# Reordering the first products of ten stages in a 12-stage fp32 transformer kernel on one core

**Profiler page.** The page is one execution under the profiler, slowest core; times in us unless marked ns, Lnnn a source line. Parts: engine busy times, 40 slices in busy tenths (PEclk is TensorE's granted clock), DMA queues, the critical chain, the costliest instruction groups (busy, mean ns, idle before and its releaser), DMA issues.

```text
span 2473.4 us, 36664 instructions
## 1 busy us (share of the span) xinstructions
PE 2367.2 (96%) x13799; PEld 1985.4 (80%) x13799; DVE 1530.7 (62%) x2538; ACT 1165.6 (47%) x2182; POOL 1080.5 (44%) x857
## 2 busy tenths in 40 slices
PE   9999999999998999999999999899889999999997
PEld 7899977887786769998788877788668999878884
DVE  6677745654225767775487765524754777457776
ACT  3566732443332346665344356434344666533433
POOL 2455522543444765553255306957211555324440
PEclk9999999999999999999999999999999999999999
DMA  8422221221333222213643253222133221423320
GB/s 284 157 92 93 77 86 38 66 63 39 90 97 135 94 79 69 72 66 137 205 136 107 88 168 113 71 89 89 38 150 108 70 83 53 155 86 105 97 84 18
DMA packets 87985, 244.09 MB, mean 99 GB/s; under 512 B 8867, under 2 KB 26275, under 8 KB 79504
## 3 DMA queue, kind: packets, MB, share of 16 engines
q1 hardware_dynamic: 75520, 186.82, 22.5%
q0 software_dynamic: 12304, 55.08, 6.6%
HBM read 211.43 MB, written 22.05 MB: 94 GB/s over the span
## 4 chain that ended last, share of the span: by engine, by line
PE 56%; DVE 23%; issue 9%; ACT 7%; POOL 5%; DMA 1%; ACTq 0%; SPq 0%; POOLq 0%; DVEq 0%
PE banks L805 12%; DVE arena L2437 9%; PE bank L805 8%; PE bank L1026 5%; PE banks L1484 5%; DVE arena_r L2544 5%; PE bank L1207 5%; ACT arena_r L1689 3%; PE bank L1509 3%; POOL arena L3226 2%; PE banks L1178 2%; ACT arena L1707 2%; PE banks L1022 2%; PE bank L1441 2%; PE banks L1193 2%
## 5 line engine op out<-in xcount | busy, mean ns | idle before, releaser
L3062 POOL TENSOR_TENSOR arena<-arena 128x1024 f32<-128x1024 f32 x192 | 364.2, 1897 | 420.8 <-DVE arena L2441 420.8
L805 PE MATMUL bank<-arena_r 128*128 128x256 f32 (+1 forms) x2747 | 444.5, 308 | 2.9 <-ACT arena_r L1689 2.6
L805 PEld LDWEIGHTS bank<-arena_r 128*128 128x128 f32 x2747 | 368.6, 189 | 23.5 <-issue 4.0
L1689 ACT ACTIVATE arena_r<-bank 128x512 fp32r<-128x512 f32 x448 | 264.0, 594 | 223.8 <-PE bank L988 169.6
L2544 DVE TENSOR_TENSOR arena_r<-bank,arena_r 128x512 fp32r<-128x512 f32 x384 | 263.4, 686 | 38.5 <-ACT arena_r L1689 37.8
L805 PE MATMUL banks<-arena_r,kv_r 128*128 128x512 f32 x768 | 256.1, 414 | 1.3 <-DVE arena L2497 1.3
L1707 ACT ACTIVATE arena<-banks,arena 128x1024 f32<-128x1024 f32 x192 | 214.4, 1117 | 76.9 <-DVE arena L2437 75.7
L1689 ACT ACTIVATE arena<-banks 128x512 f32<-128x512 f32 (+2 forms) x242 | 144.5, 601 | 215.5 <-PE banks L805 72.4
L2437 DVE TENSOR_REDUCE arena<-banks 128x1 f32<-128x1024 f32 x192 | 234.6, 1222 | 2.7 <-PE banks L805 1.0
L988 PE MATMUL bank<-const,arena 128*128 128x128 f32 x1536 | 229.6, 272 | 5.1 <-DVE kvT_r L2432 2.4
L805 PE MATMUL banks<-arena_r 128*128 128x512 f32 (+1 forms) x901 | 225.0, 393 | 7.9 <-DVE arena_r L2520 2.6
(11 more groups left out here) (337 smaller groups left out, 4513.8 us busy)
## 6 DMA issues: line engine op xcount, KB each, us to landing
arena_r<-kvx SPq DMA_DIRECT2D x32, 1024.0 KB, 5.0
kvx<-arena_r SPq DMA_DIRECT2D x8, 2048.0 KB, 6.3
wo<-in_o_a SPq DMA_DIRECT2D x64, 256.0 KB, 2.6
wq_pair<-in_o_x SPq DMA_DIRECT2D x48, 320.0 KB, 4.2
wq<-in_q_a SPq DMA_DIRECT2D x48, 256.0 KB, 2.7
wq_pair<-in_q_x SPq DMA_DIRECT2D x16, 704.0 KB, 4.0
wq_pair<-in_q_x SPq DMA_DIRECT2D x8, 1216.0 KB, 6.4
arena<-in_q_x SPq DMA_DIRECT2D x8, 1216.0 KB, 5.2
```

Source lines behind the costliest of these rows:

```text
L805: m = pe.matmul(out, w, a, start=start and n == 0, stop=stop and n == len(parts) - 1)
L1689: act.activation(out, in_, ACT.Copy).then_inc(sem(name), 1)
L3062: pool.tensor_tensor(probs[n % 4], probs[n % 4], xinv[n % 4].broadcast_to([P, LK]), ALU.mult).then_inc(sem("normed_x"), 1)
```

**Old kernel.**

| what | before |
|---|---|
| time, median of 3 runs (lowest to highest) | 2475.92 us (2474.38 to 2476.49) |
| profiled execution: its own time / its span | 2475.22 us / 2473.4 us |
| mean granted clock of TensorE | 0.988 of full speed |
| PE busy, PEld busy | 2367.2 us (96%), 1985.4 us (80%) |
| DVE, ACT, POOL busy | 1530.7 us (62%), 1165.6 us (47%), 1080.5 us (44%) |
| chain that ended last, by engine | PE 56%, DVE 23%, issue 9%, ACT 7%, POOL 5%, DMA 1% |
| DMA | 244.09 MB, mean 99 GB/s |

**Computes.**

```python
x = x + _L0_xattn_ref(_layernorm(x), ctx_512, ...)   # x0: like x1 below, without the rotation of q_big
x = x + _L0_attn_ref(_layernorm(x), ...)             # a0
x = x + _L0_ffn_ref(_layernorm(x), ...)              # f0
x = x + _L1_xattn_ref(_layernorm(x), ctx_512, ...)   # x1
x = x + _L1_attn_ref(_layernorm(x), ...)             # a1: c_q, c_kv = rmsnorm(x Wq_down), rmsnorm(x Wkv_down)
x = x + _L1_ffn_ref(_layernorm(x), ...)              # f1
...
# and so on: x2, a2, f2, x3, a3, f3

def _L1_xattn_ref(hidden_q, kv_c, Wq, w_kc_q, w_kc_kv, W_qr, W_kr, Wo):
    q_hk = (hidden_q @ Wq.T).reshape(Bv, Sv, H, K)
    q_big = jnp.einsum('bshk,hkq->bshq', q_hk, w_kc_q)
    q_big = _apply_rope(q_big, sin_q[None, :, None, :], cos_q[None, :, None, :])
    kv_r = _apply_rope(kv_c, sin_k[None], cos_k[None])
    q_r = jnp.einsum('bshq,hqr->bhsr', q_big, W_qr)
    k_r = jnp.einsum('bld,hdr->bhlr', kv_r, W_kr)
    scores = jnp.einsum('bhsr,bhlr->bhsl', q_r, k_r)
    ...
```

**Modification.**

1. `three`, called with `first`, computes the high parts' matmuls in two halves of 256 token columns, each behind two counts of `xn_hi`, and waits for `xn_lo` before the rest. Waits for all four counts ahead of it go away in a0, a2, a3, f0, f1 and in x1's first head; x0 and x3 use it for the first query; x2 keeps its waits ahead of it. `ffn` (f0, f1) now calls `three` too.
2. In x0 and x3 the first and second query come as `query(0), middle(1), query(1), narrow(1), whole(1)` in place of `middle(1), query(0), narrow(1), query(1), whole(1)`.
3. In x1 `rank_weights(0)` moves from ahead of the transposes to behind `head(0)`, on PE and on ACT.
4. In a1 the down projection goes tile by tile, each behind its own counts, the low product of a tile behind the high products of the next, and into banks 6 and 7 in place of 2 and 3.

```diff
--- before.py
+++ after.py
@@ -796,12 +796,19 @@
                 for t in range(TT):
                     pe.matmul(acc[t][:, :], zerob[:, 0:P], zerob[:, :], start=True, stop=False)
 
-            def three(out, parts, start=True, stop=True, first=None):
-
-
+            def three(out, parts, start=True, stop=True, first=None, highs=2 * KT):
+
+
+                if first:
+                    n0 = KT * before(first, "xsplit")
+                    for half in range(2):
+                        pe.wait_ge(sem("xn_hi"), n0 + 2 * half + 2)
+                        to = slice(256 * half, 256 * half + 256)
+                        for n, (w, a) in enumerate(parts[:highs]):
+                            pe.matmul(out[:, to], w, a[:, to], start=start and half == n == 0, stop=False)
+                    pe.wait_ge(sem("xn_lo"), n0 + KT)
+                    start, parts = False, parts[highs:]
                 for n, (w, a) in enumerate(parts):
-                    if first and n == 2 * KT:
-                        pe.wait_ge(sem("xn_lo"), KT * (before(first, "xsplit") + 1))
                     m = pe.matmul(out, w, a, start=start and n == 0, stop=stop and n == len(parts) - 1)
                 return m
 
@@ -854,8 +861,8 @@
                     if h >= 2:
                         pe.wait_ge(sem("ql_lo"), h0 + h - 1)
                     three(bank[6 + h % 2][:, :], [(w[h % 2][:, k * P:(k + 1) * P], a[:, k, :]) for w, a in
-                                                  ((wf_hi, xf_hi), (wf_hi, xf_lo), (wf_lo, xf_hi)) for k in range(KT)]
-                          ).then_inc(sem("ql_ready"), 1)
+                                                  ((wf_hi, xf_hi), (wf_lo, xf_hi), (wf_hi, xf_lo)) for k in range(KT)],
+                          first=None if h else st).then_inc(sem("ql_ready"), 1)
 
                 def first_context():
                     pe.wait_ge(sem("roped"), 2)
@@ -874,8 +881,12 @@
                 narrow(0)
                 whole(0)
                 norm_transposes(st)
-                pe.wait_ge(sem("xn_lo"), KT * (before(st, "xsplit") + 1))
-                for i in range(H // 2 - 1):
+                query(0)
+                middle(1)
+                query(1)
+                narrow(1)
+                whole(1)
+                for i in range(1, H // 2 - 1):
                     if st == "x0" and i == 1:
                         first_context()
                     middle(i + 1)
@@ -895,9 +906,7 @@
 
                 def head(h):
                     pe.wait_ge(sem("wq_lo"), H + h + 1)
-                    if h == 0:
-                        pe.wait_ge(sem("xn_hi"), KT * (before(st, "xsplit") + 1))
-                    else:
+                    if h:
                         pe.wait_ge(sem("qk_lo"), h)
                     three(bank[4][:, :], [(w[:, k * P:(k + 1) * P], a[:, k, :]) for w, a in
                                           ((wq1_hi, xr_hi), (wq1_lo, xr_hi), (wq1_hi, xf_lo)) for k in range(KT)],
@@ -932,9 +941,9 @@
                     three(bank[6 + h % 2][:, :], [(wr[h % 2][:, t * P:(t + 1) * P], y[h % 2][t]) for t in range(QT)]
                           ).then_inc(sem("ql_ready"), 1)
 
-                rank_weights(0)
                 norm_transposes(st)
                 head(0)
+                rank_weights(0)
                 for h in range(H):
                     big(h)
                     if h + 1 < H:
@@ -1106,12 +1115,19 @@
                     if st != "a1":
                         from_tokens(5, *chunk(0), first=st).then_inc(sem("latent_ready"), 1)
                         return
-                    parts = [chunk(0), chunk(1)]
-                    for t in range(TT):
-                        at_t = slice(t * P, (t + 1) * P)
-                        out = bank[2 + t // 2][:, (t % 2) * 256:(t % 2 + 1) * 256]
-                        m = three(out, [(a[:, k, at_t], parts[k // 2][i][:, k % 2 * 256:(k % 2 + 1) * 256])
-                                        for a, i in ((xa_hi, 0), (xf_lo, 0), (xa_hi, 1)) for k in range(KT)])
+                    parts, n0 = [chunk(0), chunk(1)], KT * before(st, "xsplit")
+
+                    def tile(t, part, name, which, start=False, stop=False):
+                        pe.wait_ge(sem(name), n0 + t + 1)
+                        return three(bank[6 + t // 2][:, (t % 2) * 256:(t % 2 + 1) * 256],
+                                     [(part[:, k, t * P:(t + 1) * P], parts[k // 2][i][:, k % 2 * 256:(k % 2 + 1) * 256])
+                                      for i in which for k in range(KT)], start=start, stop=stop)
+
+                    for t in range(TT + 1):
+                        if t < TT:
+                            tile(t, xa_hi, "xn_hi", (0, 1), start=t % 2 == 0)
+                        if t:
+                            m = tile(t - 1, xf_lo, "xn_lo", (0,), stop=t % 2 == 0)
                     m.then_inc(sem("latent_ready"), 1)
 
                 def turn_latent():
@@ -1210,10 +1226,6 @@
                             m.then_inc(sem("acc_ready"), 1)
                     m.then_inc(sem("out_done"), 1)
 
-                if st == "a1":
-                    pe.wait_ge(sem("xn_lo"), KT * (before(st, "xsplit") + 1))
-                else:
-                    pe.wait_ge(sem("xn_hi"), KT * (before(st, "xsplit") + 1))
                 latent()
                 rope(0)
                 if st == "a0":
@@ -1444,7 +1456,6 @@
                             m.then_inc(sem("acc_ready"), 1)
                     m.then_inc(sem("out_done"), 1)
 
-                pe.wait_ge(sem("xn_hi"), KT * (before("a2", "xsplit") + 1))
                 pe.wait_ge(sem("x_added"), TT * STAGES.index("a2"))
                 for g in range(G):
                     keys(g)
@@ -1474,22 +1485,17 @@
                     pe.wait_ge(sem(name + "_lo"), f0 + i + 1)
                     return [w_hi[w], w_lo[w]] if split else [w_hi[w]]
 
-                def product(b, parts, first=False):
+                def product(b, parts, first=None):
 
                     terms = [(p, xh) for p in parts] + [(parts[0], xl)]
-                    for n, (w, x_part) in enumerate(terms):
-                        if first and x_part is xl:
-                            pe.wait_ge(sem("xn_lo"), KT * (before(st, "xsplit") + 1))
-                        for k in range(KT):
-                            m = pe.matmul(bank[b][:, :], w[:, k * P:(k + 1) * P], x_part[:, k, :],
-                                          start=n == k == 0, stop=n == len(terms) - 1 and k == KT - 1)
-                    return m
+                    return three(bank[b], [(w[:, k * P:(k + 1) * P], x_part[:, k, :]) for w, x_part in terms for k in range(KT)],
+                                 first=first, highs=len(parts) * KT)
 
                 def gate(i, first=False):
                     parts = weight(0, "wg", i)
                     if not first:
                         pe.wait_ge(sem("silu_done"), f0 + i)
-                    product(0, parts, first).then_inc(sem("gate_ready"), 1)
+                    product(0, parts, st if first else None).then_inc(sem("gate_ready"), 1)
 
                 def up(i, first=False):
                     parts = weight(1, "wu", i)
@@ -1928,7 +1933,7 @@
                     if st == "a1":
                         for t in range(TT):
                             for w in range(2):
-                                src = bank[2 + t // 2][:, (t % 2) * 256 + w * P:(t % 2) * 256 + (w + 1) * P]
+                                src = bank[6 + t // 2][:, (t % 2) * 256 + w * P:(t % 2) * 256 + (w + 1) * P]
                                 act.activation(junk[:, 0:P], src, ACT.Square, accum_out=veps[:, 2 * t + w:2 * t + w + 1]
                                                ).then_inc(sem("squares"), 1)
                                 act.wait_ge(sem("squares"), 2 * t + w + 1)
@@ -2629,7 +2634,7 @@
                         for w in range(2):
                             dve.scalar_tensor_tensor(
                                 out=clat[:, t, w * P:(w + 1) * P],
-                                in0=bank[2 + t // 2][:, (t % 2) * 256 + w * P:(t % 2) * 256 + (w + 1) * P],
+                                in0=bank[6 + t // 2][:, (t % 2) * 256 + w * P:(t % 2) * 256 + (w + 1) * P],
                                 scalar=rstd[:, 2 * t + w:2 * t + w + 1], in1=row(("norm_q", "norm_kv")[w]),
                                 op0=ALU.mult, op1=ALU.mult).then_inc(sem("clat_done"), 1)
```

**Effect.** The kernel needs nearly the same time, 0.39% less.

The changed kernel takes 2466.18 us, the median of six runs (2458.93 to 2469.17), against 2475.76 us before: a ratio of 0.9961, with a 95% interval of 0.9951 to 0.9970. In a second comparison the same kernel took 2461.31 us against 2474.4 us: 0.9944 (0.9929 to 0.9959). The profiled execution of the first comparison is the slowest of its six, with a time of 2469.17 us beside its span.

A forecast was written before the change was run, and what follows sets the result against it. PE, the busiest engine, was taken to idle or do throw-away work in each stage's short serial start. Gains of about 12.5 us, less perhaps 1.5 us of returning waits, gave 11 us net: 2465 us, range 2459.5 to 2470.5.

The forecast's parts named there:

- x1's start: Start of x1: without late rank weights and throw-away matmuls ahead of the transposes, the first head starts 5.5 us earlier.
- The rival: x1's heads, x0's and x3's pairs paced by DVE, ACT or transfers: 2478 us; chances 0.07 the same, 0.03 slower.
- a1's wait: In a1, the change saves its 1.8 us.
- a0, a2 and a3: In these stages the 2.6 us for the high parts go away, less the halves' price: 1.8 us net.
- The halves: 16 matmuls of 256 columns take about 0.27 us more than the 2.08 of 8 with 512 columns.
- The step that was off: x0 and x3: the first query fills PE's 5.0 us wait for the low parts; 3.5 us net gain.
- a new bubble: x0 and x3: second pair's narrow product right before the whole one, ACT's copy between; about 0.5 us cost in each.
- f0 and f1: These two stages gain a few tenths of a us.
- The sum: All stages together gain about 12.5 us; 11 us net after waits that come back.
- waits on weights that POOL prepares: At the start of the self-attention stages, such waits give back perhaps 1.5 us.
- 0.2 us to pay in x2: x2 gains nothing from the change and only pays, 0.2 us.

**Why the prediction was right.**

The forecast was 2465 us, within 2459.5 to 2470.5, and the time was 2466.18 us against 2475.76 before; a second comparison gave 2461.31 us against 2474.4. The largest step and the direction were right for the reasons given. That the total came so close is partly luck: smaller steps were priced too high and too low, and one was misread.

- **The main cause is x1's start.** The forecast said that the first rank weights, which wait 3.03 us for their transfer, and the 24 throw-away matmuls behind them, 4.45 us, hold up the transposes, and that without them the first head starts 5.5 us earlier. It starts 5.64 us earlier, and x1 is 5.27 us shorter (444.53 to 439.26 us). With the rank weights moved alone x1 got 4.4 us and the kernel 3.4 us shorter (2472.48 against 2475.89 us); with them alone put back into the changed kernel x1 got 4.3 us longer, 443.55 against 439.21 us, and the kernel 3.9 us slower on the same chip. An earlier pair of the same two kernels, measured apart, showed no loss (2465.22 against 2466.18 us); over both pairs the medians are 2.5 us apart, so how much of the 4.3 us reaches the end of the kernel stays open. The last us of x1 comes from the token halves: the first head may now begin when two of the four tiles have their high parts, and before it waited 0.94 us for all four.
- **It passes through to the end of the stage.** The rival was that the heads are paced by other engines, so that an earlier start is given back. In five kernels whose first heads start between 5.29 and 10.93 us after the stage's first statistics, x1's length follows to within 0.5 us.
- **Why the filler mattered.** In the changed kernel the throw-away matmuls are done as the first normalised tile comes, and hold up nothing. Behind a late transfer the same 24 ran past that tile by five microseconds, and slowly, since after 3.03 us of idle time PE ran at half clock, as the windows of the kernel before show:

```profile
768.90:772.20 3.30, 3.30 (x18) 2.35 (x17) 0.12 (x1) 0.51 (x2) 2.19 (x2) 0.51 1.02 421
```

  (The last three numbers are the granted clock, 0.51 of 2.4 GHz, the DMA share and GB/s.) The Trainium skill, "TensorE: Matmul & The Clock Gate", Part 1, says that a block of the chip sets this clock by how busy PE has been of late; the trace agrees, with 0.51 behind the idle 3.03 us. That a wait of 1.83 us in a1 was followed by half clock in two traces and not in a third shows that one wait alone does not decide it. Without the throw-away matmuls, the wait left in place, x1 got 2.8 us shorter and not 4.4.
- **a1's wait.** The forecast was that the 1.8 us go away that PE waits for all four tiles' low parts ahead of a1's down projection, which now goes tile by tile. DVE's first work on the latent's statistics (kernel before, then changed) starts 2.1 us sooner, counted from the stage's first aggregation at 1209.45 and 1200.85:

```profile
1226.29 0.17 DVE L2625 TENSOR_SCALAR veps<-veps 128x4 f32<-128x4 f32 x1 [9.34 <-ACT arena L1932]
```

```profile
1215.58 0.17 DVE L2630 TENSOR_SCALAR veps<-veps 128x4 f32<-128x4 f32 x1 [7.23 <-ACT arena L1937]
```

  No run took this part out alone, but all eight traces agree: without a stretch at half clock the new a1 takes 207.97 to 208.00 us (four traces) and the old one 210.12 (one). With a stretch behind that wait the old one took 211.60 and 212.51 us, 1.5 and 2.4 us more.
- **a0, a2 and a3: the step that was misread.** The forecast gave the three stages the 2.6 us in which PE waits for high parts, less the price of the halves: 1.8 us net. The lines of the kernel before show otherwise:

```profile
403.09 2.12 PE L805 MATMUL bank<-arena_r 128*128 128x512 f32 x8 [0.84 <-ACT arena_r L1689]
...
1604.73 1.27 POOL L3126 TENSOR_TENSOR kvT_r<-wg,kvT_r 128x512 fp32r<-128x512 f32 x1
1606.14 2.10 PE L805 MATMUL bank<-arena_r,kvT_r 128*128 128x512 f32 x8 [1.13 <-POOL kvT_r L3126]
...
2203.46 2.12 PE L805 MATMUL bank<-arena_r 128*128 128x512 f32 x8 [0.84 <-ACT arena_r L1689]
```

  Only 0.84 us in a0 and 0.84 in a3 are theirs. The third wait of the 2.6 us is the 0.94 us of x1's first head, counted a second time, and a2 waited for POOL's low weights before and after, so that its halves could gain nothing. The starts moved by 0.9 us in a0 and 0.9 in a3, 1.8 us in all, which meets the forecast by luck.
- **The halves were priced too high.** The forecast took 0.27 us for 16 matmuls of 256 columns in place of 8 of 512, from durations that include each group's drain. From start to start of the next group it is 2.00 us (766.88 to 768.88) against 1.92 us (775.85 to 777.77): 0.08 us.
- **The step that was off is x3.** It and x0 were forecast to gain 3.5 us: waits of 2.05 us in x0 and 2.93 in x3 for DVE's low parts, less 0.5 for a new bubble and 0.27 for the halves in each. x0 gained 1.2 us of its 1.3. x3's first query came 3.3 and 4.5 us sooner in the two traces of the changed kernel, but the stage gained 1.35 us at best (378.54 to 377.19 us), because its third pair of weights, issued behind 4 MB of contexts, landed 14.5 us after its issue and PE waited 1.4 to 1.9 us for it. With those weights issued ahead of the contexts they took 5.6 us, the wait went, x3 took 375.54 us and the kernel 2459.63 us. The forecast took DVE's low parts for the last thing that PE waits for in x3. The transfer behind them was as late: in the kernel before it landed just as PE came for it, and the weight load waited 0.21 us:

```profile
1837.17 1.16 PEld L821 LDWEIGHTS banks<-wq_pair 128*128 128x128 f32 x6 [0.21 <-DMA wq_pair<-in_q_x]
```

  The Trainium skill, "DMA: Bandwidth & Descriptors", section "Two DMAs through the same engine are not ordered", says that descriptors within one queue of a DMA engine start in order; the 14.5 and 5.6 us agree with that. The bubble ahead of the whole product, taken at 0.5 us in the forecast, was 0.47 us.
- **f0 and f1**, for which a few tenths were forecast, show no gain that stands out: f0 took 146.46 us before and 147.04 and 146.17 us after.
- **The sum.** 5.3 in x1, 2.1 in a1, 1.8 in a0 and a3, 1.2 in x0 and up to 1.35 in x3 make just under 12 us. The forecast had 12.5, less 1.5 us for waits on weights that POOL prepares at the start of the self-attention stages; of these waits only a2's is longer, 2.17 us against 1.13, and a2's first keys still start 0.4 us sooner after the stage's first aggregation. x2 and a2, where the forecast had 0.2 us to pay in x2, came out 1.9 us longer together in both traces of the changed kernel (264.83 and 264.65 against 262.71 us), but between 0.3 us shorter and 0.7 us longer in the three others with the same code there, so that a cost of up to 2 us is neither shown nor excluded. The two comparisons gave 9.6 and 13.1 us, and the profiled executions of the kernel before and of the changed one only 6.05 us. Much of that spread goes with the stretches at 1.2 GHz: the slowest and fastest run of the changed kernel in the first comparison, 10.2 us apart, had mean clocks of 0.988 and 0.995. Runs at the same mean clock, 0.988 to 0.989, have medians of 2478.2 us before (ten runs of two comparisons) and 2467.57 us changed (three runs), 10.7 us apart. What decides in which of the runs such a stretch comes stays open; no run here was made to show it.

**What to carry to other kernels.**

Work that waits for a transfer does not belong ahead of work that waits for another engine, and least of all ahead of a filler: put it behind the first thing that needs what is already there. When a wait at the head of a stage is taken away, look at once for the next arrival behind it, by the issue and landing of the transfers in that stretch. Before a wait in a summed table is credited to a stage, find its line in the timeline: one of the three waits counted for a0, a2 and a3 was x1's. For a change of a few tenths of a per cent compare the lengths of the touched stages in the traces; x1 repeated to 0.2 us in three traces, while the medians of the whole changed kernel differed by 5 us between two comparisons.

**What the runs showed of the hardware.**

A wait of PE costs more than its length where the clock falls behind it: after 1.83 us of waiting in a1 the granted clock was 0.50 and four matmuls took 1.05 us in place of 0.64 in one run; another run with the same wait shows half clock too (0.51), and in a third it did not happen. Matmuls of 256 columns, in fp32r, cost 0.125 us each from start to start (2.00 us for 16), and of 512 columns 0.235 us (0.94 us for 4, 768.88 to 769.82), so splitting a product in two by columns is nearly free.
